# One gathered tile in 64 fetched row by row through two other queues, and no gathers for padding

### What is the reference?

```python
# layer 0: a row of hr for each edge, by source and type
hr = jnp.einsum('ni,rio->rno', feature, weight)
msg = hr[rel_type, src] * norm[:, None]
h = relu(segment_sum(msg, dst, num_segments=feature.shape[0]))
x = layernorm(x + h)
# layer 1: a row for each edge, by source
msg_in = concatenate([x[src], x[dst], edge_features], axis=-1)
messages = silu(msg_in @ W1 + b1) @ W2 + b2
aggregated = segment_sum(messages, dst) / clip(count, 1.0)[:, None]
gate_in = concatenate([x, aggregated], axis=-1)
# a sigmoid gate and a tanh transform of gate_in, a mix with x, two layer norms
```

### What does the change do?

The number of groups becomes 391 and the loop runs 48 bodies of 8 groups, then 7 groups unrolled behind it, the last with 5 tiles. In each of the 48 bodies the last tile of the last group is not gathered by GpSimd. SyncE and ScalarE each load 64 of its row numbers from SBUF into registers and issue one DMA of 512 bytes per row, into a buffer GH of its own that every body reuses. In the relational loop each queue issues its 64 rows in four lots of 16, once VectorE has signalled that GH is free; the row numbers are computed once, ahead of the loop. In the message loop SyncE issues 16 rows in each of a body's last four steps, behind its own loads, and ScalarE 12, 12, 12, 12, 8 and 8 rows in the first six, behind the activation; the row numbers are loaded body by body. TensorE (relational) and VectorE (messages) wait for the rows before that group, and VectorE's add of that group is split in two. The core of the diff:

```diff
 STEPS = 8
+HAND_SP = P // 2
+SHARES = (12, 12, 12, 12, 8, 8)
 HALF = 4
 HC = HALF * GROUP
-GROUPS = -(-EDGES // (GE * STEPS)) * STEPS
+GROUPS = -(-EDGES // GE)
 BODIES = GROUPS // STEPS
-HALVES = GROUPS // HALF
+REST = GROUPS % STEPS
+LAST_TILES = -(-EDGES // P) - (GROUPS - 1) * GROUP
+HALVES = -(-GROUPS // HALF)
...
+def in_bodies(eng, step):
+    with eng.Fori(0, BODIES) as i:
+        for s in range(STEPS):
+            step(i, s, STEPS * i + s)
+    for s in range(REST):
+        step(BODIES, s, STEPS * BODIES + s)
+def is_last(i, s):
+    return i is BODIES and s == REST - 1
+def by_hand(i, s):
+    return s == STEPS - 1 and i is not BODIES
+def tiles_of(i, s):
+    if by_hand(i, s):
+        return GROUP - 1
+    return LAST_TILES if is_last(i, s) else GROUP
+def landed(i, s):
+    per_body = STEPS // RING * GROUP - (1 if s % RING == RING - 1 else 0)
+    return 16 * (per_body * i + GROUP * (s // RING) + tiles_of(i, s))
+def by_row(nc, eng, engine, table, idx, rows, to, done):
+    _, picked = nc.values_load_multi_w_load_instructions(
+        idx, engines=[engine], min_val=0, max_val=table.shape[0] - 1,
+        skip_runtime_bounds_check_because="the rows of the table bound the inputs' node numbers")
+    for r, row in zip(rows, picked):
+        eng.dma_start(to[r:r + 1, :], table[ds(row), :]).then_inc(done[r % 2], 16)
...
+        GH = b.sb("GH", [P, P])
+        hand_src, hand_typ = b.sb("hand_src", [1, BODIES * P], I32), b.sb("hand_typ", [1, BODIES * P], I32)
+        hand_idx = b.sb("hand_idx", [1, BODIES * P], I32)
...
-            def gather(s):
-                for u in range(GROUP):
+            def gather(s, tiles):
+                for u in range(tiles):
                     col = (s % HALF) * GROUP + u
                     nc.gpsimd.indirect_dma_start(
                         out=G[s % RING][:, u * P:(u + 1) * P], out_offset=None, in_=hr,
                         in_offset=bass.IndirectOffsetOnAxis(ap=idx[s // HALF][:, col:col + 1], axis=0),
                     ).then_inc(gathered[s % RING], 16)
-            with pool.Fori(0, BODIES) as i:
-                for s in range(STEPS):
-                    g = STEPS * i + s
-                    if s % HALF == 0:
-                        pool.wait_ge(idx_ready, 2 * i + s // HALF + 1)
-                    wait_apart(pool, step_done, g + 3, passed)
-                    gather(s)
+            def step(i, s, g):
+                if s % HALF == 0:
+                    pool.wait_ge(idx_ready, 2 * i + s // HALF + 1)
+                wait_apart(pool, step_done, g + 3, passed)
+                gather(s, tiles_of(i, s))
+            in_bodies(pool, step)
         @block.sync
         def _(sp):
+            sp.dma_start(hand_src[:, :], hand[0:1, 0:BODIES * P]).then_inc(hand_loaded, 16)
+            sp.dma_start(hand_typ[:, :], hand[1:2, 0:BODIES * P]).then_inc(hand_loaded, 16)
             for to, of in loads:
                 sp.dma_start(to, of).then_inc(weights_loaded, 16)
+            sp.wait_ge(hand_ready, 1)
+            with sp.Fori(0, BODIES) as i:
+                wait_apart(sp, hand_free, i + 1, passed)
+                for r in range(0, HAND_SP, 16):
+                    by_row(nc, sp, mybir.EngineType.SP, hr, hand_idx[0:1, ds(i * P + r, 16)], range(r, r + 16), GH, hand_sp)
...
+            act.wait_ge(hand_ready, 1)
             act.wait_ge(folded, 2)
             nc.scalar.activation(keep["w2b"][:, :], fold_ps[:, 0:2 * D], ACT.Copy)
             nc.scalar.activation(keep["b2b"][:, :], fold_ps[:, 2 * D:4 * D], ACT.Copy)
-            with act.Fori(0, BODIES) as i:
-                for m in range(2):
-                    act.wait_ge(step_done, RING + 1 + STEPS * i + HALF * m + 1)
+            def step(i, s, g):
+                m = s // HALF
+                if s % HALF == 0 and not (i is BODIES and m == 1):
+                    act.wait_ge(step_done, RING + 1 + g + 1)
                     load(2 * i + m + 1, 1 - m)
+                if s == 0 and i is not BODIES:
+                    wait_apart(act, hand_free, i + 1, passed)
+                    for r in range(HAND_SP, P, 16):
+                        by_row(nc, act, mybir.EngineType.Activation, hr, hand_idx[0:1, ds(i * P + r, 16)], range(r, r + 16), GH, hand_act)
+            in_bodies(act, step)
...
+            dve.sem_inc(hand_free, 1)
+            dve.wait_ge(hand_loaded, 32)
+            nc.vector.scalar_tensor_tensor(out=hand_idx[:, :], in0=hand_src[:, :], scalar=float(NREL), in1=hand_typ[:, :],
+                                           op0=ALU.mult, op1=ALU.add).then_inc(hand_ready, 1)
...
+                if s == 0 and i is not BODIES:
+                    with dve.If(i > 0):
+                        back(g - 1, STEPS - 1)
+                        dve.sem_inc(hand_free, 1)
...
+                    rows = GH[:, :] if by_hand(i, s) and u == GROUP - 1 else G[s % RING][:, u * P:(u + 1) * P]
+                    last = nc.tensor.matmul(out, onehot[:, u * P:(u + 1) * P], rows, start=(u == 0), stop=(u == GROUP - 1))
                 return last
...
+                pe.wait_ge(gathered[s % RING], landed(i, s))
+                if by_hand(i, s):
+                    for n in range(2):
+                        pe.wait_ge(hand_sp[n], 8 * HAND_SP * (i + 1))
+                        pe.wait_ge(hand_act[n], 8 * (P - HAND_SP) * (i + 1))
...
+                if s >= STEPS - RING and i is not BODIES:
+                    if s == STEPS - RING:
+                        wait_apart(sp, hand_free, i + 1, passed)
+                        wait_apart(sp, hand_loaded[0], 16 * (i + 1), passed)
+                    n = HAND_SP // RING
+                    first = (s - STEPS + RING) * n
+                    by_row(nc, sp, mybir.EngineType.SP, hs, hand_rows[0][0:1, first:first + n], range(first, first + n), GH, hand_sp)
+                    if s == STEPS - 1:
+                        sp.dma_start(hand_rows[0][:, :], hand[0:1, ds((i + 1) * P, HAND_SP)]).then_inc(hand_loaded[0], 16)
...
+                act.wait_ge(h_added, RING + g + 1)
+                nc.scalar.activation(A[s % 2][:, :, 0:D], pre[s % 2][:, :].rearrange("p (u f) -> p u f", u=GROUP),
+                                     ACT.Silu).then_inc(silu_done, 1)
+                if s < len(SHARES) and i is not BODIES:
+                    if s == 0:
+                        wait_apart(act, hand_free, i + 1, passed)
+                        wait_apart(act, hand_loaded[1], 16 * (i + 1), passed)
+                    first = sum(SHARES[:s])
+                    by_row(nc, act, mybir.EngineType.Activation, hs, hand_rows[1][0:1, first:first + SHARES[s]],
+                           range(HAND_SP + first, HAND_SP + first + SHARES[s]), GH, hand_act)
+                    if s == len(SHARES) - 1:
+                        act.dma_start(hand_rows[1][:, :], hand[0:1, ds((i + 1) * P + HAND_SP, P - HAND_SP)]).then_inc(hand_loaded[1], 16)
+                m = s // HALF
+                if s % HALF == 1 and not (i is BODIES and m == 1):
+                    load(2 * i + m + 1, 1 - m)
+            in_bodies(act, step)
...
+                dve.wait_ge(gathered[s % RING], landed(i, s))
+                dve.wait_ge(silu_done, g + 1)
+                n = GE
+                if by_hand(i, s):
+                    n = GE - P
+                    for part in range(2):
+                        dve.wait_ge(hand_sp[part], 8 * HAND_SP * (i + 1))
+                        dve.wait_ge(hand_act[part], 8 * (P - HAND_SP) * (i + 1))
+                    nc.vector.tensor_tensor(pre[s % 2][:, n:GE], h_ps[s % 2][:, n:GE], GH[:, :], ALU.add).then_inc(hand_free, 1)
+                nc.vector.tensor_tensor(pre[s % 2][:, 0:n], h_ps[s % 2][:, 0:n], G[s % RING][:, 0:n], ALU.add).then_inc(h_added, 1)
...
+        "hand": np.stack([a[:(BODIES + 1) * STEPS * GE].reshape(BODIES + 1, STEPS * GROUP, P)[:, -1].reshape(-1) for a in (src_p, typ_p)]),
```

More of the change, by code:

```diff
@@ L244, in _, with phase_relational @@
                     ranges()
-def phase_relational(nc, keep, meta, wts, hr, update_weights):
+def phase_relational(nc, keep, meta, wts, hand, hr, update_weights):
     w2T, wgt_top, wgt_bot, b2, bgt, gamma, beta = update_weights
@@ L285, in phase_relational @@
         step_done = b.sem("step_done")
+        hand_loaded, hand_ready, hand_free = b.sem("hand_loaded"), b.sem("hand_ready"), b.sem("hand_free")
+        hand_sp = [b.sem(f"hand_sp{i}") for i in range(2)]
+        hand_act = [b.sem(f"hand_act{i}") for i in range(2)]
         passed = keep["passed"]
@@ L370, in _, with step @@
             prepare(0, 0, 1)
+            dve.sem_inc(hand_free, 1)
+            dve.wait_ge(hand_loaded, 32)
+            nc.vector.scalar_tensor_tensor(out=hand_idx[:, :], in0=hand_src[:, :], scalar=float(NREL), in1=hand_typ[:, :],
+                                           op0=ALU.mult, op1=ALU.add).then_inc(hand_ready, 1)
             dve.wait_ge(weights_loaded, 16 * len(loads))
```

(181 more changed lines are left out.)

### Where does the old version spend its time?

One profiled execution on the slowest core, in us unless ns is written; L12 is line 12 of the kernel. 1 busy time (PEld: TensorE's weight loads), 2 busy tenths in 40 slices (PEclk: granted clock), 3 DMA queues, 4 the chain that ended last, 5 costly groups with the idle time before them and its releaser, 6 DMA issues. The chain is left out here.

```text
span 8409.1 us, 102443 instructions
## 1 busy us (share of the span) xinstructions
PE 4842.4 (58%) x27788; PEld 4467.7 (53%) x27789; DVE 3571.6 (42%) x8473; ACT 715.3 (9%) x854; POOL 6129.1 (73%) x6354
## 2 busy tenths in 40 slices
PE   5333334444444444444567667777777777777763
PEld 3333333343344444444566666666666767777753
DVE  3223333333333333344544444444444445555559
ACT  1000000000000000000111111111111111111126
POOL 4777777777777777777377777777777777777774
PEclk7556566566666666666788888888889999999986
DMA  4111111111111111111544444444444444444432
GB/s 161 55 55 55 54 55 55 55 55 54 54 55 54 55 54 54 55 54 54 161 134 133 133 133 133 133 133 133 133 133 133 133 133 133 133 133 133 133 85 63
DMA packets 409015, 808.65 MB, mean 96 GB/s; under 512 B 158016, under 2 KB 196928, under 8 KB 406592
## 3 DMA queue, kind: packets, MB, share of 16 engines
q0 software_dynamic: 200704, 411.44, 17.7%
q1 hardware_dynamic: 133456, 336.68, 11.4%
q10 hardware_dynamic: 74352, 56.34, 2.2%
HBM read 759.02 MB, written 44.96 MB: 96 GB/s over the span
## 5 line engine op out<-in xcount | busy, mean ns | idle before, releaser
L294 POOL DMA_INDIRECT G<-hr,idx x3136 | 2972.5, 948 | 1008.3 <-issue 935.6
L674 POOL DMA_INDIRECT mG<-hs,mmeta_sb x3136 | 2959.2, 944 | 980.1 <-issue 950.2
L402 PE MATMUL ps<-G,S 128*128 128x128 f32 x6272 | 1333.6, 399 | 1947.1 <-DMA G<-hr,idx 1946.1
L402 PEld LDWEIGHTS ps<-G,S 128*128 128x128 f32 x6272 | 1255.9, 306 | 2016.6 <-issue 1464.4
L839 PE MATMUL ps<-Hd,ST 128*128 x6272 | 1065.9, 340 | 1026.9 <-DVE ST L740 1026.9
L839 PEld LDWEIGHTS ps<-Hd,ST 128*128 128x128 f32 x6272 | 977.8, 246 | 1182.5 <-issue 1182.5
L809 DVE TENSOR_TENSOR pre<-ps,mG 128x1024 f32<-128x1024 f32 x392 | 480.1, 1225 | 1728.6 <-DMA mG<-hs,mmeta_sb 1620.3
L345 DVE TENSOR_SCALAR S<-iota_row,rel,w_sb 128x128 f32<-128x128 f32 x3136 | 854.8, 363 | 37.8 <-issue 23.5
L845 PE MATMUL ps<-A,mS 128*128 128x129 f32 x6272 | 842.1, 291 | 5.3 <-ACT A L715 5.3
L845 PEld LDWEIGHTS ps<-A,mS 128*128 128x128 f32 x6272 | 819.5, 210 | 5.4 <-ACT A L715 5.4
L354 DVE TENSOR_TENSOR HU<-HU,ps 128x128 f32 x392 | 112.5, 287 | 1533.9 <-PE ps L402 1533.8
(11 more groups left out here) (112 smaller groups left out, 2649.9 us busy)
## 6 DMA issues: line engine op xcount, KB each, us to landing
dst_all<-in_dst_row SPq DMA_DIRECT2D x392, 512.0 KB
ea<-in_edges SPq DMA_DIRECT2D x392, 256.0 KB
G<-hr,idx POOLq DMA_INDIRECT x3136, 2.5
mG<-hs,mmeta_sb POOLq DMA_INDIRECT x3136
hr<-hr_stage ACTq DMA_DIRECT2D x14, 1344.0 KB, 6.4
xT_sb<-in_xT SPq DMA_DIRECT2D x14, 448.0 KB, 4.6
x_in<-in_x SPq DMA_DIRECT2D x14, 448.0 KB, 5.2
x<-nx_sb ACTq DMA_DIRECT2D x14, 448.0 KB, 4.0
```

The costliest lines, as they stand in the source:

```text
L294: nc.gpsimd.indirect_dma_start(out=G[s % RING][:, u * P:(u + 1) * P], out_offset=None, in_=hr, in_offset=bass.IndirectOffsetOnAxis(ap=idx[ ...
L402: last = nc.tensor.matmul(out, onehot[:, u * P:(u + 1) * P], G[s % RING][:, u * P:(u + 1) * P], start=(u == 0), stop=(u == GROUP - 1))
L674: nc.gpsimd.indirect_dma_start(out=G[s % RING][:, u * P:(u + 1) * P], out_offset=None, in_=hs, in_offset=bass.IndirectOffsetOnAxis(ap=meta ...
```

### How fast was the old version?

| what | value |
|---|---|
| time, median of 3 | 8413.54 us (8411.6 to 8413.55) |
| profiled execution, its own time | 8410.93 us |
| its span | 8409.1 us |
| PE busy | 4842.4 us (58%) |
| DVE busy | 3571.6 us (42%) |
| ACT busy | 715.3 us (9%) |
| POOL busy | 6129.1 us (73%) |

### What happened to the run time?

Run time went down by 1.7%.

The changed kernel takes 8267.15 us (median of 4, 8262.71 to 8270.66) against 8413.55 us before, run beside it: a ratio of 0.9825, 95% interval 0.9808 to 0.9842, or 146.4 us less. The profiled execution took 8262.71 us.

The account below looks back on a forecast made before the run. GpSimd's row gathers were taken to bound both edge loops: 59 fewer in each, 73.9 + 73.7 = 147.6 us off 8413.5, gives 8265.9; with 4 us for set-up and late rows, 8270 us, range 8250 to 8340.

Parts of the forecast that it names:

- Padding: In both edge loops, 11 of 3136 tiles hold no edges and need no gather: 22 gathers, 27.5 us less.
- Rows by hand: In both edge loops, 48 tiles each go from GpSimd to SyncE and ScalarE: 96 gathers, 120 us less.
- Set-up and late rows: Allowance over both loops for the longer set-up and a few rows arriving late: 4 us added.
- The room in the queues: SyncE and ScalarE must issue 64 rows in about 79 us; issues 0.50 us apart leave over half for register loads.
- the limit: Each queue's 64 rows in about 79 us: 1.23 us a row, a step less for reuse of the one buffer.
- The strongest rival: Register loads cost about 1.05 us, rows 1.55 us: bodies last 99 us, not 79; about 10,200 us; slower given 0.13.

### Why was the prediction right?

**The cause.** Both edge loops, relational and message, run at the pace at which GpSimd issues its gathers, one in 1.25 us, and the change takes 59 of 3136 away in each. It measured 146.4 us less (ratio 0.9825, interval 0.9808 to 0.9842), and of the 148.5 us between the two profiled spans 69.5 and 69.9 lie in the two gather loops, counted from the second gather of the relational loop. Four kernels put 22, 22, 118 and 166 gathers less than before on GpSimd, counted over both loops: padding dropped with the rows still fetched, 0.9973; padding dropped alone, 0.9958; the change, 0.9825; the change with a second tile by hand in the relational loop and the index load kept timely, 0.9753. At 8407 us those are 23, 35, 147 and 208 us; at 1.25 us a gather 28, 28, 148 and 208 are due.

**The sum.** I forecast 59 x 1.2526 + 59 x 1.2484 = 147.6 us less, then added 4 us: 8270 us, measured 8267.15. The mechanism was right; that the sum came within 3 us is in part luck, since by the medians two terms are off by some 8 us each, against each other, and the 4 us do not show.

- *Padding* was put at 22 gathers, 27.5 us. Dropped alone it gave 35 us. The rest lies behind the gathers: from the last message gather's start to the end of the span it was 8409.1 - 8092.7 = 316.4 us and is 8260.6 - 7950.6 = 310.0, and between the loops 4179.0 - 4032.7 = 146.3 us became 143.4. With the padding dropped alone the two are 310.2 and 143.6, so it is not the rows by hand that shortened them. That is 9 us that I had not counted. The last group now has five tiles where it had eight, which leaves less to do behind the last gather; that this is the reason was not tested.
- *Rows by hand* were put at 96 gathers, 120 us. Against padding dropped alone the change gives 0.0133 x 8404 = 112 us. Leaving the rows out of the changed kernel is worth 6 us more, and adding them to a kernel that gathers the tile anyway costs 10; both are within the intervals, as 120 for 112 is, so the size is not settled. The gathers themselves are not slowed: in the message loop they are 1.2483 us apart without rows and 1.2485 with them.
- *Set-up and late rows* were put at 4 us. In the changed kernel the second gather starts at 107.44 us against 107.29 before, and its trace shows no matmul of the relational loop and no add of the message loop waiting for the rows by hand.

**The room in the queues.** I compared 1.23 us a row, the limit, with 0.50 us between two issues of ScalarE's queue, and took the rest for enough to load registers. It was: 0.47 us a row, loads included. The two issues compared were index loads of 0.34 us each; a row's issue takes 0.235. The strongest rival took a register load to cost up to the 1.05 us that VectorE is idle ahead of computing rel, and so a row 1.55 us. On SyncE and ScalarE a row with its load cost 0.47, so that condition was far from met. By the program VectorE works out three values from the one word that it loads in that gap, so the gap need not be the load's price.

**What the argument missed.** The limit of a row was not only the tile's own deadline. With a second tile by hand in the relational loop, 128 rows per queue and body, the same arithmetic still says yes, 62 us of 78, and the kernel took 8449.36 us, slower than before the change (1.0045). ScalarE's load of the next indices stood behind all the rows in its queue; VectorE waited 656.2 us for it, and GpSimd 267.0 us for VectorE. With 96 rows ahead of the load and 32 behind it these waits fell to 25.7 and 14.3 us and the kernel took 8196.68 us, ratio 0.9753. The change as made has the first of these orders, but its 30 us of rows end before the load is due: VectorE's wait for it is 10.1 us, once, ahead of the loop.

The Trainium skill, Perfetto Trace Analysis, section DMA Optimizations, says that where descriptor generation is the bottleneck, balancing DMAs across the engines that can issue them may help. This case agrees: GpSimd is busy with gathers of 944 ns, and 96 tiles moved to two other queues gave 112 us.

The Trainium skill, DMA: Bandwidth & Descriptors, section "Issuing engines are not separate DMA queues", says that issuing from several engines saves only the issuing time, usually small beside the transfer. Here that time is the whole bound: GpSimd is busy 944 ns with a gather and starts one every 1.25 us, and gathers one after another set both loops.

### What carries over to other kernels?

Where one engine's issue of gathers sets the pace, count instructions times interval: each one moved away is worth about its interval, as long as the queues that take it have time. Check not only that the moved work fits into a loop body, but what stands behind it in the same queue: a small load late by program order cost more than all the rows, and moving it between them turned 1.0045 into 0.9753. Measure the parts apart even when the sum is right: here, by the medians, one term was some 8 us too small and another 8 too large.

### What did the runs show of the hardware?

One gather was hit by VectorE. Ahead of the relational loop of the changed kernel VectorE computes the row numbers, one instruction with two inputs in SBUF, and GpSimd's first gather starts inside it. From the timelines of VectorE and of GpSimd:

```profile
99.30 6.54 DVE L440 SCALAR_TENSOR_TENSOR hand_idx<-hand_src,hand_typ 1x6144 int32<-1x6144 int32 x1
```

```profile
100.39 6.75 POOL L347 DMA_INDIRECT G<-hr,idx  x1 [49.81 <-issue]
107.44 0.95 POOL L347 DMA_INDIRECT G<-hr,idx  x1 [0.30 <-issue]
```

The gather ends at 107.14 us, 1.30 us after VectorE's 105.84, and in the kernel without rows, which lacks that instruction, no gather lasts over 1295 ns: it looks as if it could only begin when VectorE was done. In the four other traces with the instruction the longest gather is again 6752 or 6754 ns. The Trainium skill, SBUF — State Buffer, section "SBUF: two separate sides", describes such a lock: VectorE in certain modes, or with two inputs in SBUF against a GpSimd operation that reads SBUF, holds a port pair for its whole instruction. The trace agrees, for one gather in each execution. That gather is about 5.5 us longer than the first gather before the change, but it also starts 5.3 us earlier, so the second one starts when it did (107.44 us above; before, as below), and against that kernel nothing is lost. Why the first starts earlier is open, and a shorter instruction there, or a later one, was not tried.

```profile
107.29 0.96 POOL L294 DMA_INDIRECT G<-hr,idx  x1 [0.30 <-issue]
```

A row DMA of 512 bytes with its row number in a register costs SyncE 225 ns and ScalarE 235 ns for the issue, and 0.47 us with loads and address arithmetic. That is over a third of a gather's interval of 1.25 us, though a gather brings 128 rows.
